# Softmax denominators turned in 32x32 blocks by VectorE and inverted once per row, in a one-core macaron layer

### What is the reference?

```python
sim = jnp.cumprod(agree, axis=-1).sum(axis=-1) / DEPTH        # 8 heads, 2048 x 2048, per batch
sim = jnp.where(mask[None, None], -jnp.inf, sim)               # causal
attn = jax.nn.softmax(sim, axis=-1)
V = (x @ Wv).reshape(Bx, Tx, H, DH).transpose(0, 2, 1, 3)      # DH = 32
ctx = jnp.einsum('bhqk,bhkd->bhqd', attn, V)
ctx = ctx.transpose(0, 2, 1, 3).reshape(Bx, Tx, d)
return ctx @ Wo
```

### Which lines change?

ScalarE's copy is gone. VectorE turns `dn` from PSUM into `dd` in blocks of 32x32 at a fixed place of its order (`turn_in`), which also signals `dd_ready`. As the 32 partitions of a block held the same 32 numbers, after the turn each partition holds one denominator 32 times. Part 0 of `recip` inverts one column of each of the 16 blocks into `inverse` (128 x 16); part 1 turns `inverse`, repeated 32 times with a stride of zero, back into `dd`. `divide` waits for part 1 in each case.

```diff
--- before.py
+++ after.py
@@ -93,6 +93,7 @@
             mask16=sb("mask16", [P, P], F16),
             before16=sb("before16", [P, P], F16),
             ones16=sb("ones16", [P, P], F16), ones32=sb("ones32", [P, DH]),
+            inverse=sb("inverse", [P, CH // DH]),
             minus_half=sb("minus_half", [P, 2 * TT]), act_idle=sb("act_idle", [P, 1]),
 
             mv=sb("mv", [P, 2, TT, 2]), var=sb("var", [P, 2, 2, TT]), rstd=sb("rstd", [P, 2, 2, TT]),
@@ -1268,6 +1269,7 @@
     dd = sb("dd", [P, NG2, CH])
     heads = sb("heads", [P, NG2, CH])
     kept = sb("kept", [P, CH])
+    inverse = mem["inverse"]
 
     early_keys = sb("early_keys", [P, QC // 2, H, CH], F16)
     KT = [early_keys[:, 0], early_keys[:, 1], late_keys[:, 0], late_keys[:, 1]]
@@ -1347,6 +1349,11 @@
     behind_of = {what: order[i - 1] if i else None for i, what in enumerate(order)}
     pieces = {start_of(n) // 2 + k: what for n in range(NC) for k, what in PIECES[n].items()}
     read_in = {w[1]: k for k, what in pieces.items() for w in what if w[0] == "read" and w[2] == TT - 1}
+
+    turn_in = {}
+    for G in range(NC * NG2 - 1):
+        behind = 1 if (G + 1) % (QC * NG2) == 0 else 3
+        turn_in[(last_of[G] + behind) // 2] = G
 
     def kept_number(n, g):
 
@@ -1663,12 +1670,6 @@
                                  scale=early.gain[kd]).then_inc(last.sems["aT_all_ready"] if kd == KD - 1
                                                                 else s["next_aT"], 1)
 
-        def read_denominators(G):
-            act.wait_ge(s["den_done"], ones_number[ones_of_group[G][-1]] + 1)
-            if G >= NG2:
-                act.wait_ge(s["divided"], G - NG2 + 1)
-            nc.scalar.copy(dd[:, G % NG2, :], dn[:]).then_inc(s["dd_ready"], 1)
-
         def rest():
             early_values(1, 0)
             th_of(1)
@@ -1678,10 +1679,6 @@
             for q in range(NS):
                 for hp in range(NP2):
                     exps(q, hp)
-                G = group_of(q)
-
-                if G and q == first_of[G] + (2 if G % (QC * NG2) else 0):
-                    read_denominators(G - 1)
                 what, n, part = beside.get(q - 1, (None, None, None))
                 if what == "turn":
                     yT_of(n, part, misc)
@@ -1695,7 +1692,6 @@
                     act.wait_ge(s["qT_done"], NC * TURNS)
                     act.wait_ge(s["kT_done"], NC * TURNS)
                     early.weight_hi(act, NEXT_WEIGHTS[q - start_of(NC - 1)])
-            read_denominators(NC * NG2 - 1)
 
         beside_last = {1: [lambda: early_yT(0)], 3: [lambda: th_of(0)], 4: [lambda: early_values(0, 0)],
                        6: [lambda: early_values(0, 1)], 7: [lambda: early_yT(1)]}
@@ -1821,15 +1817,26 @@
             v.tensor_copy(kept[:], cx[G % 2][:]).then_inc(s["cx_kept"], 1)
             dve.wait_ge(s["cx_kept"], kept_number(n, g) + 1)
 
-        def recip(n, g, half):
-            dve.wait_ge(s["dd_ready"], n * NG2 + g + 1)
-            q = slice(half * CH // 2, (half + 1) * CH // 2)
-            v.reciprocal(dd[:, g, q], dd[:, g, q]).then_inc(s["norm_chain"], 1)
+        def turn_denominators(G):
+
+            dve.wait_ge(s["den_done"], ones_number[ones_of_group[G][-1]] + 1)
+            v.transpose(dd[:, G % NG2, :], dn[:]).then_inc(s["dd_ready"], 1)
+
+        def recip(n, g, part):
+
+            if part == 0:
+                dve.wait_ge(s["dd_ready"], n * NG2 + g + 1)
+                turned = dd[:, g, :].rearrange("p (n r) -> p n r", r=DH)[:, :, 0]
+                v.reciprocal(inverse[:], turned).then_inc(s["norm_chain"], 1)
+            else:
+                dve.wait_ge(s["norm_chain"], (n * NG2 + g) * 2 + 1)
+                v.transpose(dd[:, g, :].rearrange("p (n r) -> p n r", r=DH),
+                            inverse[:].unsqueeze(2).to_broadcast([P, CH // DH, DH])).then_inc(s["norm_chain"], 1)
 
         def divide(n, g, half=None):
             G = n * NG2 + g
             q = slice(0, CH) if half is None else slice(half * CH // 2, (half + 1) * CH // 2)
-            dve.wait_ge(s["norm_chain"], G * 2 + (2 if half is None else half + 1))
+            dve.wait_ge(s["norm_chain"], G * 2 + 2)
             if n % QC == 0:
                 source = kept
             else:
@@ -1866,12 +1873,16 @@
             low_of(1)
             queries_of(1)
             for m in range(NS // 2):
+                if m in turn_in:
+                    turn_denominators(turn_in[m])
                 if m * 2 in pair_number:
                     sums(m * 2)
                 for what, *args in pieces.get(m, ()):
                     do[what](*args)
+            turn_denominators(NC * NG2 - 1)
+            for part in range(2):
+                recip(NC - 1, 1, part)
             for half in range(2):
-                recip(NC - 1, 1, half)
                 divide(NC - 1, 1, half)
             return [begin(add, NC - 1, half, bank) for half, bank in enumerate((misc, dn))]
```

### What did one profiled run look like?

One profiled execution on the slowest core, in us unless ns is written; L12 is line 12 of the kernel. 1 busy time (PEld: TensorE's weight loads), 2 busy tenths in 40 slices (PEclk: granted clock), 3 DMA queues, 4 the chain that ended last, 5 costly groups with the idle time before them and its releaser, 6 DMA issues.

```text
span 1182.3 us, 32181 instructions
## 1 busy us (share of the span) xinstructions
PE 1159.9 (98%) x13005; PEld 911.6 (77%) x13005; DVE 882.0 (75%) x1928; ACT 686.3 (58%) x999; POOL 272.4 (23%) x322
## 2 busy tenths in 40 slices
PE   7999999999999989999999999999999999999998
PEld 6888899989989857555464564558888989998987
DVE  6877568888876787877779777667855468788774
ACT  4545445455444467887877778774554454545543
POOL 3661721122112000001000000006525502223322
PEclk9999999999999999999999999999999999999999
DMA  9702235343403455140552122016104315646522
GB/s 285 222 1 94 95 108 164 113 155 127 144 18 110 72 92 74 21 91 3 90 75 48 28 48 46 2 38 149 55 19 157 121 54 161 168 112 155 127 51 54
DMA packets 145006, 110.82 MB, mean 94 GB/s; under 512 B 73132, under 2 KB 132856, under 8 KB 144888
## 3 DMA queue, kind: packets, MB, share of 16 engines
q1 hardware_dynamic: 135672, 92.27, 30.3%
q0 software_dynamic: 9216, 16.85, 6.3%
HBM read 57.59 MB, written 34.73 MB: 78 GB/s over the span
## 4 chain that ended last, share of the span: by engine, by line
PE 89%; DVE 6%; issue 2%; ACT 1%; POOL 1%; DMA 0%; ACTq 0%; DVEq 0%; SPq 0%; POOLq 0%
PE f_up L294 29%; PE f_down L326 10%; PE f_down L327 10%; PE f_down L328 10%; PE a_cx L1564 8%; PE a_S L1543 8%; PE a_dn L1576 4%; PE a_misc L1500 2%; PE a_misc L1460 2%; PE f_side L1148 1%; DVE a_probs L1855 1%; PE f_side L1066 1%; DVE a_dd L1827 1%; PE f_side L1075 1%; ACT a_probs L1657 1%
## 5 line engine op out<-in xcount | busy, mean ns | idle before, releaser
L305 ACT ACTIVATE f_h<-f_up,vecT 128x512 f32<-128x512 f32 x256 | 176.6, 690 | 380.2 <-PE f_up L294 377.6
L1657 ACT ACTIVATE a_probs<-a_S 128x1024 f32<-128x1024 f32 (+3 forms) x320 | 273.2, 900 | 53.8 <-PE a_S L1547 25.7
L315 DVE TENSOR_TENSOR f_h_lo<-f_h,f_h_hi 128x512 fp32r<-128x512 f32 x256 | 176.2, 690 | 131.1 <-ACT f_h_hi L305 130.5
L1855 DVE TENSOR_TENSOR a_probs<-a_probs 128x2048 f32<-128x2048 f32 (+2 forms) x78 | 147.4, 1890 | 43.2 <-ACT a_probs L1657 34.6
L305 ACT ACTIVATE f_h_hi<-f_up,vecT 128x512 fp32r<-128x512 f32 x256 | 174.6, 682 | 0.0
L1564 PE MATMUL a_cx<-a_probs,a_V 128*32 128x512 f32 (+3 forms) x1280 | 150.0, 529 | 0.2 <-DVE a_heads L1840 0.2
L326 PE MATMUL f_down<-f_w_hi,f_h_hi 128*128 128x256 f32 x512 | 145.4, 284 | 0.3 <-DVE f_h_lo L315 0.3
L327 PE MATMUL f_down<-f_w_lo,f_h_hi 128*128 128x256 f32 x512 | 144.3, 282 | 0.0
L328 PE MATMUL f_down<-f_w_hi,f_h_lo 128*128 128x256 f32 x512 | 144.1, 281 | 0.0
L326 PE MATMUL f_down<-f_ew_hi,f_h_hi 128*128 128x256 f32 x512 | 143.3, 280 | 0.0
L327 PE MATMUL f_down<-f_ew_lo,f_h_hi 128*128 128x256 f32 x512 | 142.9, 279 | 0.0
(11 more groups left out here) (194 smaller groups left out, 2254.1 us busy)
## 6 DMA issues: line engine op xcount, KB each, us to landing
f_aT_all<-in_L_ffn_inter_w SPq DMA_DIRECT2D x32, 512.0 KB, 3.9
f_aT_all<-in_L_ffn_output_w SPq DMA_DIRECT2D x32, 512.0 KB, 4.7
slots_in<-f_zeros SPq DMA_DIRECT2D x16, 516.0 KB, 11.3
f_aT_all<-slots_in SPq DMA_DIRECT2D x16, 516.0 KB, 4.5
out<-x_all SPq DMA_DIRECT2D x9, 512.0 KB, 3.3
x_all<-in_L_attn_x SPq DMA_DIRECT2D x8, 512.0 KB, 8.9
moe_rows<-f_zeros SPq DMA_DIRECT2D x8, 512.0 KB, 8.5
a_moe<-moe_rows SPq DMA_DIRECT2D x6, 512.0 KB, 4.7
```

The lines of the kernel that those rows point to most:

```text
L305: i = self.nc.scalar.activation(to, self.up_ps[k % UP_BANKS][:], ACT.Gelu_apprx_tanh, bias=bias)
L315: nc.vector.tensor_tensor(lo, h, hi, ALU.subtract).then_inc(self.h_split, 1)
L1657: nc.scalar.activation(probs[:, q % P_RING, hp * 2:hp * 2 + 2, lo:CH], S[hp][:, :, lo:CH], ACT.Exp).then_inc(exp_done[hp], 1)
L1855: v.tensor_tensor(total, total, probs[:, (q + 1) % P_RING, :, lo:CH], ALU.add).then_inc(s["summed"], 1)
```

### How fast was the old version?

| | us |
|---|---|
| median of 3 runs | 1185.36 |
| lowest of them | 1183.85 |
| span of the profiled execution | 1182.3 |
| TensorE busy | 1159.9 (98%) |
| VectorE busy | 882.0 (75%) |
| ScalarE busy | 686.3 (58%) |
| GpSimd busy | 272.4 (23%) |

### What did the forecast say?

The prediction took TensorE to bound the attention stage, with the chain of waits partly through VectorE. Savings of 3.5, 1 and 0.5 us summed to 5 us off 1185.4, giving 1180.3 us, between 1174 and 1187.

### Faster or slower?

The edit hardly moved the run time (+0.21%).

| | before | changed |
|---|---|---|
| median, us | 1184.59 | 1187.31 |
| lowest, us | 1183.32 | 1184.07 |
| span of the profiled execution, us | 1182.3 | 1183.9 |
| TensorE busy in it, us | 1159.9 | 1159.6 |
| VectorE busy in it, us | 882.0 | 854.6 |

The changed kernel is slower: ratio 1.0021, 95% interval 1.0012 to 1.0030. It is a small difference, but clear of the measurement, and on the other side of the forecast of 1180.3 us. (One run of the kernel before, 1929.63 us, was disturbed; the ratio leaves it out.) The forecast started from 1185.36 us, the median of the first three runs of the kernel before; all eight have 1184.59.

A forecast was written before the change was run, and what follows sets the result against it.

The forecast's parts named there:

- VectorE loses about 31 us of work: Attention stage: 55.8 us of reciprocals go, turns and small reciprocals add 25 us, so VectorE has about 31 us less work.
- The reciprocals hold 11.3 us of the chain, 6 us of that can go, and 3.5 count in the middle of the stage: Attention-stage chain: reciprocal time falls from 11.3 to 5.2 us; as TensorE takes over as limit, 3.5 us are counted.
- The second half of the last division gives 1 us: Stage's end: the last division's second half no longer waits for a reciprocal of its own, saving 1 us.
- the first half would wait as long as before: Last division, first half: waits about as long as before, 0.7 + 0.2 + 0.7 against 1.67 us.
- ScalarE's copies out of the way give 0.5 us: Attention stage: sixteen ScalarE copies of 0.592 us no longer stand in the way of the exponentials, saving 0.5 us.
- The hand-over of the bank to VectorE costs nothing in the sum: Attention stage: the turn's place in VectorE's order got no cost in the 5 us sum, only in a slower alternative.
- the strongest way to the other side: Turns in VectorE's order delay sums and TensorE's next denominators: 15 turns cost 0.7 us each, nothing saved, 1196 us.
- The granted clock: Attention stage: TensorE was taken as busy at the full granted clock; no term for a lower clock.

### Why was the prediction wrong?

The forecast was 1180.3 us, five less than the 1185.4 it started from; measured were 1187.3 us, slower by a ratio of 1.0021 (1.0012 to 1.0030). **The main cause is the hand-over of the one PSUM bank of denominators from ScalarE to a place in VectorE's order that has long operations ahead of it.** VectorE empties the bank only when its own queue gets there, and at three of sixteen groups TensorE stood for it, 2.70, 1.98 and 1.07 us. VectorE had itself been idle for 2.5 to 3.5 us within the 10 us ahead of each of these turns: what held the bank was the work that stood in front of the turn in its order. With only those three turns moved ahead of other VectorE work the kernel took 1181.5 us, 5.8 us less; with the hand-over alone, the old reciprocals kept, it took 1191.6 us, 7.3 more than the kernel before.

Point by point:

- *VectorE loses about 31 us of work.* Near: one by one, two reciprocals of 1.744 us became 1.66 us of turns and a small reciprocal, 1.83 us a group or 29 us in all, and VectorE's busy time in the whole span fell by 27.4 us (882.0 to 854.6). The 30.4 us that it fell in the stage, 304.3 to 273.9, hold work that slid past the stage's end. A turn was put at the 0.686 us of a copy of the same size and takes 0.71; the small reciprocal was put at 0.2 us and takes 0.24. The Trainium skill, "Vector Engine (DVE) Microarchitecture Reference", section 3.8, "The reshape front-end and per-opcode configuration", says of the 32x32 transpose that it is "Pipelined to sustain one element per cycle per lane"; by that rule it costs what a plain pass costs, and the trace agrees, 0.709 us against 0.686.
- *The reciprocals hold 11.3 us of the chain, 6 us of that can go, and 3.5 count in the middle of the stage.* The mechanism was right, the size too high. Of the 11.3 us, 1.67 us was the last group's first reciprocal, for which the forecast itself expected no gain, and it scaled that down with the rest. With ScalarE keeping the hand-over and the inversion alone by turns the whole kernel gained 2.8 us. Of this 2.3 us had come in by the end of the last denominators (789.31 to 786.97 us in the two profiles).
- *The second half of the last division gives 1 us.* Missed: it gave nothing. From the end of the last denominators to the start of the last addition the old kernel takes 9.68 us, and so does the one with the inversion alone. The second half was ready earlier, but its projection stands in TensorE's order behind the first (1.93 us) and six matmuls of the next stage (1.6 us), and those stand behind the first half, which came no sooner: its projection began 4.22 us after the last denominators, against 4.23. That the first half would wait as long as before was forecast rightly.
- *ScalarE's copies out of the way give 0.5 us.* They gave nothing that can be seen: 1181.48 us without them (and three turns early), 1181.55 us with them. In the kernel before ScalarE stood idle for 50 us of the stage in front of its exponentials, waiting for TensorE's scores.
- *The hand-over of the bank to VectorE costs nothing in the sum.* This is the step that failed. It was named as the strongest way to the other side, but as 0.7 us at each of 15 turns, and the sum had no term for it. It was neither: nothing at twelve of the fifteen groups that have a successor, and 5.8 us at three. The forecast gave VectorE's busy time (304 of 390 us) and said that the engine lags behind its own program in places, but carried no wait there. What mattered was where in its order the turn stood, and what stood ahead of it: with the hand-over alone VectorE was busy for 38.6 us more than in the changed kernel, and yet TensorE's waits at groups 12 and 13 were the same (1.96 and 1.04 us against 1.98 and 1.07). The chain of the kernel before already ran largely through VectorE from 626 to 646 us, and the longest wait appeared at 630; in that stretch the old ScalarE copy had begun to read the bank 1.44 us after it was full.
- *The granted clock.* The forecast counted none. In the changed kernel's profile the clock stood at the lower level, 1.2 GHz, for 3.4 us from the end of the wait of 2.70 us on. Between two profiles with the same wait of 2.0 us at the same group, the one where the clock fell for 3.4 us needed 1.69 us more to the next group's denominators. The Trainium skill, "TensorE: Matmul & The Clock Gate", section "Terms", puts the penalty at about the throttled time times the share of pulses withheld; by that rule 3.4 us at half level cost 1.7 us, an estimate, and the trace agrees. The medians hold a mixture, as every run's mean clock over the span shows: with the turn behind the 2.70 us wait moved alone, four runs at full clock (1.000) took 1182.8 us in the mean and six at 0.998, which had a fall, 1183.8. At full clock the waits are worth less than their length: the two shorter ones, 3.05 us together, cost 0.9 us, and the one of 2.70 us cost 1.6 us by a single run (1183.5 us against 1181.9 with none of the three). So some 2.5 to 3 of the 5.8 us are the waits themselves, an estimate, and one fall adds 1.7. The 1 to 1.6 us that are left stay open: no run held the clock, and the changed kernel's profiled execution, with one fall, took 1185.6 us, 1.7 less than its median. The hand-over alone, with the old reciprocals, still cost 6.3 us in the one run in which the clock did not fall (1190.7 us against 1184.35).

So the balance is -2.8 us for the inversion by turns and +5.8 us for the hand-over by VectorE. The second is the difference between the changed kernel and the one with the inversion alone, so this sum closes by itself (to 0.2 or 0.3 us, by which the kernel before differed between the times of measuring); the independent witnesses are the three moved turns, which give the same 5.8 us back, and the hand-over alone, 7.3 us with a VectorE that is busy for 38.6 us more than in the changed kernel. That TensorE's three waits in the changed kernel's profile also add up to 5.8 us is in part chance: at full clock they cost less than their length, and the fall of the clock adds to them.

### What carries over to other kernels?

When an operation that frees a buffer moves to another engine, do not ask how busy that engine is but what stands ahead of the operation in its order at each place, and how long that takes, against the moment at which the next writer needs the buffer. A small operation that others wait for belongs ahead of long ones that nobody waits for yet; here the place of three operations of 0.7 us was worth twice what the cheaper inversion gained. And TensorE, where it bounds the kernel, may pay for a wait a second time by a lower clock at its end.

### What did the runs show of the hardware?

- A turn in 32x32 blocks of 128x512 f32 takes 0.71 us from PSUM, 0.70 us from SBUF in place, and 0.71 us from a source repeated with a stride of zero; a plain copy from PSUM takes 0.69 us. The repeated source costs nothing extra.
- A reciprocal is dear by the column: 1.744 us for 256 columns and 0.244 us for 16 (these 32 columns apart), so 6.25 ns a column ((1744 - 244) / 240), an estimate from these two.
- A wait of TensorE of 2.0 to 3.7 us can come with 3.4 us at the lower clock level, which began between 0.4 us before the wait's end and 1.3 us behind it in the five falls seen, but need not: the same wait of 1.98 and 1.99 us at the same place had such a fall in one profile and not in another.
- The same kernel runs with and without such a fall: with group 9's turn moved, four of eleven runs had a mean clock of 1.000 over the span and took 1182.8 us in the mean, six had 0.998 and took 1183.8 us.
